# Joining a global and a windowed attention into one program, with the second one's first tiles placed in the first one's drain

### Which function is being tuned?

```python
# part one, H=8, KV=2, D=32, x: (8, 512, 128)
q, gate = split(x @ Wq); k = x @ Wk; v = x @ Wv
q, k = partial_rope(q), partial_rope(k)
attn = softmax(q k^T / sqrt(D))
x = layernorm(x + ((attn v) * silu(gate)) @ Wo)
# part two, twice; 8 heads of 64, windows of 64 with the window before
h = shift_token(x)
q, k, v = split(h @ wqkv)
q, k = rotary_xpos(l2norm(q) * qs, l2norm(k) * ks)
x = x + local_attention(q, k, v) @ wo
h = layernorm(shift_token(x)) @ w1 + b1
a, g = split(h)
x = x + (a * gelu(g)) @ w2 + b2
# at the end
out = layernorm(x)
```

### What does the change do?

Both parts become one block. Each part returns its per-engine programs, and those of part two are generators that pause after each of their eight unrolled steps; the drain of part one advances them, four steps on each engine, and runs them to the end afterwards. The loads and constants of part two's attention (weights, tables, mask) are issued and computed at the start of the kernel. Buffers of part two that are needed later share memory with buffers of part one that are dead by then; of `vmix` and `kT` only the parts that need zeros are cleared. In the drain three results of part one are written to the bank of the head pieces. Cut to its core, with indentation changes left out:

```diff
+Programs = namedtuple("Programs", "sync gpsimd tensor scalar vector last")
+Early = namedtuple("Early", "load prepare")
+def advance(program):
+    next(program, None)
...
-            drain(B, 0, cur=False, nxt=False, prev=True)
+        drain(B - 1, 1)
...
+        early.load(sp)              # sync, behind the load of xtok
...
             def gated(n, g):
                 pool.wait_ge(rden_link.sem, rden_link.at(n, 3 * g + 3))
+            pool.wait_ge(outs_ready.sem, outs_ready.at(n, 2 * g + 2))
...
+            early.prepare(pool)     # gpsimd, ahead of the first batch
+        def drain(n, p):            # gpsimd
+            advance(following_part)
+            gated(n, 0)
+            advance(following_part)
+            advance(following_part)
+            gated(n, 1)
+            advance(following_part)
+            deviation(n)
+            for _ in following_part:
+                pass
...
+        def drain(n, p):            # tensor
+            weighted(n, p, 0, TT - 1)
+            scores_t(n, p, 6, 3)
+            scores_t(n, p, 7, 0, 1)
+            scores_t(n, p, 7, 2, 3)
+            pe.wait_ge(max_ready.sem, max_ready.at(n, 2 * H))
+            pe.wait_ge(outs_ready.sem, outs_ready.at(n, 1))
+            advance(following_part)
+            for t in range(TT - 1):
+                weighted(n, p, 1, t, HEAD_BANK)
+            pe.wait_ge(xs_ready.sem, xs_ready.at(n - 1, 2))
+            advance(following_part)
+            weighted(n, p, 1, TT - 1, HEAD_BANK)
+            pe.wait_ge(outs_ready.sem, outs_ready.at(n, 2 * KV))
+            advance(following_part)
+            out_project(n, HEAD_BANK)
+            advance(following_part)
+            turn_result(n, HEAD_BANK)
+            pe.wait_ge(xs_ready.sem, xs_ready.at(n, 2))
+            for _ in following_part:
+                pass
...
+        def drain(n, p):            # scalar
+            exponentials(n, 6, 3)
+            keep(n, 0, dens, DEN_BANK)
+            exponentials(n, 7, 0, 1, 2, 3)
+            keep(n, 0, outs, O_BANK)
+            advance(following_part)
+            advance(following_part)
+            keep(n, 1, dens, HEAD_BANK)
+            keep(n, 1, outs, O_BANK)
+            advance(following_part)
+            advance(following_part)
+            keep_result(n, HEAD_BANK)
+            for _ in following_part:
+                pass
...
+        def drain(n, p):            # vector
+            for half in range(2):
+                reciprocals(n, rden_chain, 0, half)
+            gates(n, p, rden_chain, 0)
+            advance(following_part)
+            advance(following_part)
+            for half in range(2):
+                reciprocals(n, rden_chain, 1, half)
+            gates(n, p, rden_chain, 1)
+            advance(following_part)
+            residual(n, norm, HEAD_BANK)
+            statistics(norm)
+            advance(following_part)
+            normalise(n, norm)
+            norm.add(dve.tensor_copy(xtok[:, bass.ds(n * TT, TT), :], y[:]))
+            for _ in following_part:
+                pass
...
         def over_tiles(engine, l, step, between=lambda i: None):
             for i in range(2 * TT):
                 step(l * B + i // TT, i // TT, i % TT, lambda lag, i=i: lag <= i)
                 between(i)
+                if l == 0:
+                    yield
...
+    def load(sp):
+        for s in signals:
+            sp.sem_inc(s.sem, s.lead * s.per * s.unit)
+        sp.dma_start(xpos[:], io["xpos"].rearrange("(t p) a b d -> p t a b d", p=P)).then_inc(consts_in, 16)
+        sp.dma_start(mask[:], io["mask"]).then_inc(consts_in, 16)
+        load_attention(sp, 0)
...
-            pool.memset(v[:], 0.0).then_inc(consts_set, 1)
-            pool.memset(vmix[:], 0.0).then_inc(consts_set, 1)
-            pool.memset(kT[:], 0.0).then_inc(consts_set, 1)
+    def prepare(pool):
+        pool.memset(mhalf[:], -0.5).then_inc(mhalf_set, 1)
             pool.wait_ge(consts_in, 32)
             for i in range(2):
                 for c in range(2):
                     pool.tensor_copy(maskb[:, i, c], mask[:, i, c:c + 1, :].to_broadcast([P, PAIRS, P])).then_inc(consts_cast, 1)
             pool.tensor_copy(identb[:], ident[:]).then_inc(consts_cast, 1)
+        tables(pool, 0)
...
+        def clear():                # gpsimd, after its step 0 of part two
+            pool.wait_ge(*last["g0_weighted"])
+            pool.memset(vmix[:, 0], 0.0).then_inc(consts_set, 1)
+            pool.memset(kT[:, :, 2 * TT * W - W:2 * TT * W], 0.0).then_inc(consts_set, 1)
```

More of the change, by code:

```diff
@@ L1 @@
+from collections import namedtuple
 from contextlib import ExitStack
@@ L103, in sb, with build @@
+def build(nc, io):
+    with ExitStack() as ctx, ExitStack() as sems:
         def sb(name, shape, dt=F32):
             return ctx.enter_context(nc.sbuf_tensor(name, shape, dt))
[L106 to L189, removed]
-            drain(B, 0, cur=False, nxt=False, prev=True)
@@ L192, in first_pieces @@
-        def first_pieces():
-            return [x for x in HEAD if x not in (("turn", 6), ("turn", 7))]
+        ident = sb("ident_sb", [P, P])
+        xtok = sb("xtok", [P, B * TT, C])
+        xs = sb("xs", [P, B, XW])
+        early = [sb("b_wqkv", [P, 3 * INNER]), sb("b_wo", [P, PAIRS, C]), sb("b_qs", [P, 2, LD]),
+                 sb("b_xpos", [P, TT, 2, 2, LD]), sb("b_tab", [P, TT, 2, 2, LD]), sb("b_mask", [P, 2, 2, P]),
+                 sb("b_maskb", [P, 2, 2, PAIRS, P], BF16), sb("b_identb", [P, P], BF16), sb("b_mhalf", [P, 2 * LH])]
@@ L196, in global_attention_block @@
+        with ExitStack() as memory:
+            one = global_attention(nc, io, sems, memory, xtok, xs, ident)
+        two, first = windowed_ffn(nc, io, sems, ctx, early, xtok, xs, ident, one.last)
         block = ctx.enter_context(nc.Block())
@@ L199, in _ @@
         def _(sp):
[L200 to L230, removed]
+            one.sync(sp, two.sync(sp), first)
         @block.gpsimd
         def _(pool):
[L234 to L262, removed]
-                pool.tensor_copy(v[:, g], qkv[p][:, :, NQK + g * D:NQK + (g + 1) * D]).then_inc(v_ready.sem, 1)
-            def deviation(n):
-                pool.wait_ge(norm_link.sem, norm_link.at(n, 1 + 2 * TT))
-                pool.sem_inc(passed, 1)
-                pool.tensor_scalar(rstd[:, 0, :], mv[:, :, 1], LN_EPS, None, ALU.add).then_inc(rstd_link.sem, 1)
-                pool.wait_ge(rstd_link.sem, rstd_link.at(n, 1))
-                pool.sem_inc(passed, 1)
-                pool.tensor_tensor(rstd[:, 1, :], rstd[:, 0, :], mhalf[:], ALU.pow).then_inc(rstd_link.sem, 1)
-            def batch(n, p, cur, nxt, prev):
-                if cur:
-                    keep_v(n, p, 0)
-                if nxt:
-                    duplicate_q(n + 1)
-                if prev:
-                    gated(n - 1, 0)
-                if nxt:
-                    duplicate_k(n + 1)
-                if prev:
-                    gated(n - 1, 1)
-                if cur:
-                    keep_v(n, p, 1)
-                if prev:
-                    deviation(n - 1)
-            def head(n, p):
-                duplicate_q(n)
-                duplicate_k(n)
-            over_batches(pool, head, batch, batch)
@@ L296, in _ @@
+            one.gpsimd(pool, two.gpsimd(pool), first)
         @block.tensor
         def _(pe):
-            pe.wait_ge(consts_in, CONSTS)
-            pe.wait_ge(consts_set, SETS)
-            def piece(n, p, name, banks=(HEAD_BANK,)):
-                kind, i = name
-                k = PIECE[name]
-                bank = ps[:, banks[k % len(banks)], :]
-                last_one = k - len(banks)
-                if last_one >= 0:
-                    pe.wait_ge(head_read.sem, head_read.at(n, last_one + 1))
-                    if HEAD[last_one][0] == "gate":
-                        pe.wait_ge(gate_ready.sem, gate_ready.at(n, HEAD[last_one][1] + 1))
-                elif k == 0:
-                    pe.wait_ge(head_read.sem, head_read.past(n, NP))
-                if kind == "xT":
-                    pe.wait_ge(x_loaded.sem, x_loaded.at(n, 1))
-                    for t in range(TT):
-                        last = pe.transpose(bank[:, t * P:(t + 1) * P], xstage[:, t, :], ident[:])
-                elif kind == "qkv":
-                    if i == 0:
-                        pe.wait_ge(head_read.sem, head_read.at(n, 1))
-                    last = pe.matmul(bank[:, 0:NQKV], xT[p][:, i * P:(i + 1) * P], wqkv[:], start=True, stop=True)
-                elif kind == "gate":
-                    last = pe.matmul(bank, wgate[:, i * P:(i + 1) * P], xT[p][:], start=True, stop=True)
-                else:
-                    if k == FIRST_TURN:
-                        pe.wait_ge(split_link.sem, split_link.at(n, split_link.per))
-                        pe.wait_ge(dup_ready.sem, dup_ready.at(n, 2))
-                    for t in range(TT):
```

(214 more changed lines are left out.)

2064 lines of the change are left out of this document (1230 added, 834 removed).

### What does the profiler show before the change?

How to read it: one execution, slowest core, us unless ns; L and a number is a source line. 1 busy time by engine, 2 the same in 40 slices (tenths; PEclk the granted TensorE clock), 3 DMA queues, 4 the chain that set the end, 5 groups by cost and what they waited for, 6 DMA issues and landing times.

```text
span 1219.3 us, 27951 instructions
## 1 busy us (share of the span) xinstructions
PE 1069.2 (88%) x8896; PEld 649.1 (53%) x8896; DVE 899.7 (74%) x1416; ACT 786.1 (64%) x2012; POOL 597.5 (49%) x542
## 2 busy tenths in 40 slices
PE   4799999999999844899999997997899999997995
PEld 3555554554554321566666666443566666666442
DVE  1557767677676532899999995664899999996685
ACT  3455665556555401899999996332899999997343
POOL 2001011010110026999999993213899999994232
PEclk8899999999999767999999998998999999999998
DMA  3000000000000003111111110100111111110001
GB/s 104 1 10 2 10 10 0 9 0 9 9 0 1 1 1 95 30 28 36 30 30 34 26 34 18 37 1 26 27 37 27 34 34 26 34 32 22 1 27 44
DMA packets 34418, 28.62 MB, mean 23 GB/s; under 512 B 13450, under 2 KB 24500, under 8 KB 34356
## 3 DMA queue, kind: packets, MB, share of 16 engines
q1 hardware_dynamic: 34356, 27.84, 9.4%
HBM read 8.82 MB, written 2.10 MB: 9 GB/s over the span
## 4 chain that ended last, share of the span: by engine, by line
PE 27%; issue 15%; DVE 10%; POOL 8%; ACT 1%; POOLq 1%; DVEq 1%; SPq 0%; DMA 0%; ACTq 0%
PE ps_b L1222 6%; PE ps_b L1074 5%; PE ps_b L1231 4%; DVE b_ss L1413 3%; POOL b_qk L1002 3%; PE ps_b L1144 3%; PE ps_b L1169 3%; PE ps_b L1128 2%; POOL b_rn L983 2%; DVE b_rc L1406 2%; PE ps_b L1106 2%; POOL b_rn L978 2%; DVE b_rs L1408 2%; PE ps_b L1118 1%; DVE xs L1497 1%
## 5 line engine op out<-in xcount | busy, mean ns | idle before, releaser
L1319 ACT ACTIVATE b_probs<-ps_b,b_bias,b_rn 128x128 f32<-128x128 f32 x512 | 226.6, 463 | 17.9 <-DVE b_bias L1427 17.9
L618 DVE TENSOR_REDUCE a_nmax<-ps_a 128x2 fp32r<-128x1024 f32 x128 | 155.1, 1212 | 106.4 <-PE ps_a L343 104.2
L524 ACT ACTIVATE a_probs<-ps_a 128x512 f32<-128x512 f32 x256 | 145.6, 600 | 118.5 <-PE ps_a L354 116.9
L983 POOL TENSOR_TENSOR b_rn<-b_rn,b_mhalf 128x16 f32<-128x16 f32 x64 | 187.3, 2927 | 0.7 <-POOL b_rn L978 0.7
L1074 PE MATMUL ps_b<-b_wqkv,b_hT 128*128 128x512 f32 x256 | 128.6, 627 | 24.5 <-POOL b_hT L971 16.8
L1439 DVE TENSOR_TENSOR b_probs<-b_probs,b_rden 128x512 f32<-128x512 f32 x128 | 147.2, 1190 | 2.2
L989 POOL TENSOR_TENSOR b_qk<-b_rc,b_rs 128x512 f32<-128x512 f32 x64 | 81.4, 1272 | 66.3 <-DVE b_rs L1408 66.3
L354 PE MATMUL ps_a<-a_qT,a_kT 97*128 97x512 f32 x256 | 109.9, 478 | 2.1 <-ACT a_probs L524 2.1
L343 PE MATMUL ps_a<-a_kT,a_qT 96*128 96x512 f32 x256 | 100.4, 474 | 10.8 <-DVE a_nmax L618 9.4
L1319 ACT ACTIVATION_READ_ACCUMULATOR b_probs<-ps_b,b_bias,b_rn 128x1 f32 x512 | 107.1, 209 | 0.0
L995 POOL TENSOR_TENSOR b_qk<-b_rc,b_rs 128x512 f32<-128x512 f32 x64 | 107.0, 1672 | 0.0
(11 more groups left out here) (120 smaller groups left out, 2384.1 us busy)
## 6 DMA issues: line engine op xcount, KB each, us to landing
b_vmix<-b_v SPq DMA_DIRECT2D x128, 128.0 KB, 2.3
a_xstage<-in_x SPq DMA_DIRECT2D x8, 256.0 KB, 2.9
out_x<-xtok SPq DMA_DIRECT2D x8, 256.0 KB, 2.3
b_wqkv<-in_wqkv SPq DMA_DIRECT2D x2, 768.0 KB, 5.2
a_qT<-a_nmax SPq DMA_DIRECT2D x64, 2.0 KB, 1.9
c_w<-in_w SPq DMA_DIRECT2D x2, 341.0 KB
b_xpos<-in_xpos SPq DMA_DIRECT2D x1, 512.0 KB, 4.2
b_wo<-in_lwo SPq DMA_DIRECT2D x2, 256.0 KB, 5.4
```

What stands on the lines that cost most here:

```text
L524: act.activation(probs[:, h // G, h % G, t, :], ps[:, ST_BANK + i % NST, :], ACT.Exp, scale=SM_SCALE).then_inc(exp_ready.sem, 1)
L618: dve.tensor_reduce(nmax[:, h, 2 * half:2 * half + 2], ps[:, S_BANK:S_BANK + 2, :], AX_X, ALU.max, negate=True).then_inc(max_ready.sem, 1)
L983: pool.tensor_tensor(rn[:, t, :], rn[:, t, :], mhalf[:], ALU.pow).then_inc(rn_link.sem, 1)
L1319: act.activation(probs[:, t % 2, e, :], ps[:, S_BANK + r, a * P:(a + 1) * P], ACT.Exp, scale=rn[:, t, h:h + 1], bias=bias[:, t % 2, e:e + ...
```

### How fast was the old version?

| what | value |
|---|---|
| median of 3 runs | 1223.87 us |
| the profiled execution, its own time | 1221.1 us |
| its span in the trace | 1219.3 us |
| mean granted TensorE clock | 0.959 |
| busy: PE, DVE, ACT, POOL | 88%, 74%, 64%, 49% |
| end of the first batch's GpSimd duplications | 22.3 us |
| last softmax weights of part one | 425.8 us |
| second block: first memset, tables built from, first tile copied | 453.3, 465.3, 468.3 us |

### Faster or slower?

New time over old: 0.9758, so faster.

| | before | after |
|---|---|---|
| median | 1223.41 us (4 runs, 1222.3 to 1226.42) | 1193.45 us (4 runs, 1192.94 to 1195.49) |
| ratio | | 0.9758, 95% interval 0.974 to 0.9775: faster |
| span of the profiled execution | 1219.3 us | 1192.1 us |
| mean granted clock | 0.959 | 0.967 |

The account below looks back on a forecast made before the run. The prediction took a chain at the seam, not an engine, to limit the kernel. From 1223.9 us it took 33 for the seam and added 6 at the start: 1197 us, range 1187 to 1208.

Parts of the forecast that it names:

- The chain at the seam is the limit, not an engine: At the seam, after the last softmax weights: one engine at a time busy, TensorE working 27.9 of 44 us.
- The set-up is 15 us on the path: Between the global part's drain and the local part's tiles: the change takes 15 us of set-up off this path.
- Tile work delays the drain; the last copy into xs at 466, and tile 4 with it, 33 us gained: At the seam: tiles 0 to 3 share the drain but delay its chain; tile 4 starts at 466, not 499.6.
- GpSimd's casts and tables stand ahead of the first batch's duplications, 6 us lost: At the kernel's start: query duplication moves from 19.75 to about 26 us, 6 us lost ahead of the first scores.
- The strongest way to be slower: Late set-up loads hold up the first batch by 15 us, waits stretch the drain; ends at 1230; slower 0.03.

### Why was the prediction right, and where it was not?

The forecast was 1197 us in a range of 1187 to 1208, faster; the kernel took 1193.45 us (before 1223.41, ratio 0.9758). The main cause of the gain is that four tiles of the local attention run in the drain of the global one, where before mostly one engine at a time was busy; the second cause is that the set-up no longer stands on the path. Together: the time from the copy of the first group's result to the projection of tile 4 fell from 73.95 to 42.87 us. With the set-up early but no tile in the drain the kernel took 1210.4 us (13.0 us gained); with the tiles in the drain but loads, casts and tables at the seam 1197.0 us (26.4 us gained). The overlap is the larger part in either order: 26.4 us if it comes first, 17.0 us if the set-up does. The 26.4 also hold the joining of the blocks, and loads that now run beside the last softmax weights.

- **The chain at the seam is the limit, not an engine: right.** Busy times of the engines stayed within 2 us, but for GpSimd's smaller clears (597.5 to 591.4 us), and the time still fell by 30. One reading was loose: the 27.9 of 44 us that TensorE worked were counted from 409 us, but the drain begins with the copy of the first group's result. From there to the last copy into xs TensorE worked 13.8 of 27.4 us, so the room for tiles was larger than that number says. The Trainium skill, "Trainium Architecture — The Big Picture", section "Inside one NeuronCore", says that each engine has its own instruction stream and that they meet only through semaphores. The trace agrees: in the changed kernel tile 0's projection starts at 428.00 us, while ScalarE has yet to copy the first group's result (428.73).
- **The set-up is 15 us on the path: right.** With it alone at the outset, the time from that copy to tile 4 fell by 15.1 us. That is its worth behind a drain without tiles; with tiles in the drain it was 3.5 us of the kernel's time (6.6 us of this stretch), because the loads of a set-up begun at the seam ran beside the last softmax weights. The prediction took both off together and did not have to split them. The joining of the blocks and the smaller clears are in all of these kernels, and no run takes them out. In the trace before, the clears ended at 460.2 us and the mask's load came later, at 461.1, so the clears were not what the set-up waited for.
- **Tile work delays the drain; the last copy into xs at 466, and tile 4 with it, 33 us gained: the mechanism was right, the size 2 us too good.** It was 31.1 us from the first group's copy on; by the clock of the kernel tile 4 came at 471.6 us, 28.0 earlier, as the whole seam began 3 us late. The second group's copies were put at 442 and began at 443.8, but that is 15.0 us behind the first group's copy, where the forecast had 16.3, so the squares and first projections cost no more than was put down for them. What was short lies behind them. The drain's normalisation was ready at 459.5 us and waited until 465.2 behind the tiles' maxima and rotation. Then its four operations took 3.02 us instead of the 1.11 us that they take in the drain before, while GpSimd was adding. And tile 4 came 1.5 us after the last copy into xs began. With only two tiles in the drain the drain ended 8 us earlier, but the kernel took 1202.6 us, as the two tiles behind it needed 20.1 us.
- **GpSimd's casts and tables stand ahead of the first batch's duplications, 6 us lost: wrong.** This is the step that failed. It held that the casts and tables delay the first batch. I had the order in GpSimd's queue the wrong way round; in the change they stand behind the duplications, where GpSimd has nothing to do, and the first maximum moved from 31.28 to 31.40 us (30.50 in a second profile of the changed kernel). With the casts and tables really put ahead the kernel took 1198.2 us, 4.7 more, so the price was about right, for a place where they are not.
- **What no term held: the global part itself took about 3 us more.** From its first maximum to its last it was 384.9 us before and 387.9 after. So the sum came out at -33 + 6 = -27, and the profiled span moved by -31.1 (seam) + 0.1 (start) + 2.9 (global part) + 0.8 (behind tile 4) = -27.3. The two agree by luck: the 5.9 us that the start did not cost were nearly made up by 1.9 at the seam, 2.9 in the global part and 0.8 behind tile 4. Against the medians, which moved by -30.0, the forecast was 3.6 us too slow. The profiled execution before was 2.3 us faster than its median, so part of the 2.9 may belong to that execution and not to the change.

The strongest way to be slower, late loads that hold up the first batch, did not come: the first maximum was at most 0.1 us later than before.

### What carries over to other kernels?

At a seam between two pipelined parts, look at how many engines are busy at once: a drain with one engine at work has room for the first tiles of the next part, and each tile put there gave here about half of its steady period, as it also lengthens the drain. Issue the next part's loads long before the seam; the constants computed from them may then stand where the computing engine is idle, but not ahead of work that the first stage waits for (4.7 us here), and better not beside VectorE's work on the chain (1.2 us). Gains of removing a set-up and of overlapping the same stretch don't add up (13.0 and 26.4 gave 30.0 here), and the order in each engine's queue decides who pays, so read where in its function a moved call lands.

### What did the runs show of the hardware?

**The granted clock moves the end of a part whose code is the same.** From the first to the last maximum (a reduction of scores by VectorE, 128 in all) of the global part it was 384.9 us before and 385.3 with the loads at the seam, and 387.9, 388.0, 387.5, 387.5, 389.2 and 387.7 in the six profiles with loads at the outset (the changed kernel twice: 387.9 and 387.7). The 389.2 is the kernel with casts and tables at the drain, and 1.2 us of it are VectorE's normalisation beside the casts. In the loop between, all eight agree within 0.8 us over 96 maxima; the differences arise in the first batch (the first 16 maxima take 45.2 to 45.4 or 46.5 to 46.6 us) and in the last (the last 15 take 43.7 to 47.9), where TensorE has gaps. There the granted clock falls from 2.4 to 1.2 GHz for a few microseconds and comes back, not in the same places, and the length follows it. The first batch takes 45.2 to 45.4 us in the five profiles with a mean granted clock of 0.89 there, and 46.5 to 46.6 in the three with 0.82. The last batch takes 43.7 and 43.9 us at 0.96 and 0.95 (the two without early loads), 44.4 to 44.5 at 0.92 (three), 46.1 at 0.89 (two) and 47.9 at 0.88 (with the casts beside it). The last batch before and in the changed kernel (window; us; busy time and count of TensorE, its weight loads, VectorE, ScalarE, GpSimd; granted clock; share and GB/s of DMA):

```profile
372.55:416.21 43.66, 40.12 (x216) 19.42 (x216) 28.64 (x34) 20.14 (x38) 4.35 (x6) 0.96 0.02 1
```

```profile
373.21:419.26 46.05, 42.72 (x216) 19.78 (x217) 28.79 (x34) 20.27 (x38) 4.36 (x6) 0.89 0.02 1
```

The window from 380 to 385 us in the first and in the second profile of the changed kernel:

```profile
380.00:385.00 5.00, 4.54 (x19) 1.60 (x21) 4.67 (x4) 2.25 (x5) 0.00 (x0) 0.71 0.02 0
```

```profile
380.00:385.00 5.00, 4.54 (x24) 2.18 (x25) 4.16 (x4) 2.75 (x6) 0.00 (x0) 1.00 0.02 0
```

These two are the same code: 0.71 in one, 1.00 in the other. The Trainium skill, "TensorE: Matmul & The Clock Gate", section "What's actually happening", states that an idle array runs at 1.2 GHz and a busy one at 2.4, and that the number of slow matmuls at a kernel's start varies between runs of one kernel. The profiles agree on the first: the clock was 0.50 while TensorE stood idle during the set-up. The variation shows here near the end of the global part too, by 0.71 against 1.00 in the two profiles above. What stays open is why all six profiles with early loads are 2.2 us or more above the two without, and why their last batch has the lower clock. In the changed kernel the tables are built by 28.3 us, so the set-up does not run beside the last batch. A shift of the clock's falls against the work is only a guess; no run separated the two.

**GpSimd and VectorE slow each other.** GpSimd's duplication of the keys takes 1.40 us while VectorE subtracts in the same buffers and 0.40 us when it runs alone (in the run with casts and tables ahead of the duplications). The four mask casts take 2.29 us alone and 3.60 us beside VectorE's subtractions. VectorE's four normalisations take 1.11 us in the drain before and 3.02 us beside GpSimd's adds. Either engine can be the one that pays: beside the normalisation of the last batch the casts kept their 2.29 us, and the normalisation took 2.34 instead of 1.12. The Trainium skill, "GPSIMD Engine Reference", section "1. Specifications", says that GpSimd shares its SBUF interfaces with VectorE; these pairs agree with it.
